# VectorE makes the negative pass ahead of its own sign in each step of a two-layer graph attention kernel

## The chip, the cores and the metric

The kernel runs on one core of a Trainium2 chip. The metric is the device time of one execution in microseconds (us), lower is better. The engines are TensorE (PE; PEld is its weight load), VectorE (DVE), ScalarE (ACT), GpSimd (POOL) and SyncE (SP), which here only issues DMAs.

## The reference

There are 4096 nodes with 128 features and an adjacency matrix `adj` of 4096 x 4096 with about one entry in a thousand set. Each layer adds an attention over the neighbours to its input. The second layer, which the change concerns, has four heads of 32 columns and leaky scores:

```python
h = (x @ W).reshape(N, H, D)
si = jnp.einsum('nhd,d->nh', h, a1)
sj = jnp.einsum('nhd,d->nh', h, a2)
e = si[:, :, None] + sj.T[None, :, :]
e = jnp.where(e > 0, e, ALPHA * e)
e = jnp.where(adj[:, None, :] > 0, e, NEG_INF)
attn = jax.nn.softmax(e, axis=-1)
out = jnp.einsum('nhm,mhd->nhd', attn, h).reshape(N, H * D)
```

After it come a normalisation with gamma and beta and the residual sum.

## The kernel before

The first layer takes the span up to about 250 us; in it adj is turned into a mask of bytes that stays in SBUF.

**Second layer.** exp of a leaky score is a product of a factor of the row and a factor of the neighbour, with one pair of factors where si + sj is positive and another where it is negative. So for each head the kernel needs two sums over neighbours: of those with a positive score, weighted with V of kind 0, and of those with a negative score, weighted with V of kind 1. V is kept as three bf16 parts of 33 columns (99 in all).

The work is cut into 8 units u0 to u7: unit u is head u // 2 and half c = u % 2 of the rows (16 row tiles). A unit has 8 groups g of 4 neighbour tiles, and each group has a slot, a buffer of 128 x 8192 bytes, of which there are four. What is done for a group:
- ScalarE writes the signs of si + sj for three of the four neighbour tiles of the slot (L400), VectorE for the fourth (`sign`, L868, "its own sign"). Both wait until the slot is free, that is until TensorE has done the negative sweep of four groups ago.
- VectorE's mask pass (L968) combines the signs with the adjacency mask, so that the slot holds 8-bit ones where there is an edge with positive score. It waits for `signs` of ScalarE and for `own_signs`.
- TensorE's positive sweep (L640), P(g): 64 pairs of weight load and matmul, slot times V of kind 0.
- VectorE's negative pass (L975) turns the slot into ones at the edges with negative score. It waits for `pos_done`, the end of P(g).
- TensorE's negative sweep N(g) (L640 too) with V of kind 1. Its end is `group_done`.

Every engine's order is written out by hand. TensorE's is P(g), N(g-1), P(g+1), N(g), over the edges of units too. VectorE's is in `unit`: in step g the mask pass of g, early hooks, the sign of g + 1, the negative pass of g - 1, late hooks. At the start of a unit it reduces the PSUM banks of kind 0 of the unit before (`reduce_banks`, L929, four operations, which wait for the end of P(7) of that unit), in step 1 as an early hook those of kind 1 (which wait for N(7)), and in steps 2 to 6, as early hooks, it makes the five steps of `combine` (L945 to L958) for the unit before. Late hooks prepare V of the next head (`v_weighted` L908, `v_remainder` L913, `v_low` L917): in units u1, u3 and u5 behind steps 3, 5 and 7, in u2, u4 and u6 behind steps 1, 3 and 5; in u0 behind steps 0, 2, 3 and 4. In u7 the late hooks of steps 6 and 7 are statistics for the last normalisation (L1023, L1026). Units u1 to u6 are run in a hardware loop of three turns with two units each. Behind u7 the last negative pass, the last reduces and combine, and the normalisation follow (the tail), with DMAs that fetch x1 and store the output.

Of the kernel before, what the change touches and what calls it, by code (L numbers as in the profile page):

```python
# [39 lines left out]
GROUPS = T // GT  # L40
# [27 lines left out]
def build(nc, x, adj, w_fc, w_fc_t, b_fc, w_att, w1, w1_t, a, gamma, beta, eye, si_rows, x1_dram, out):  # L68
    with ExitStack() as ctx:
# [618 lines left out]
        def _(dve):  # L688
# [87 lines left out]
            for step in range(6):  # L776
                if step < 4:
                    g = Hbuf[:, 8 * step:8 * step + 8]
# [5 lines left out]
                if 1 <= step < 5:  # L784
                    g = Hbuf[:, 8 * step - 8:8 * step]
# [73 lines left out]
            def sign(h, c, g):  # L859

                u = h * HALVES + c
                if not (isinstance(u, int) and u == 0 and g < SLOTS):
                    dve.wait_ge(group_done, u * GROUPS + (g - SLOTS + 1))
                if g == 0:
                    dve.wait_ge(sib_in[c], h * 16 + 16)
                t = g * GT + GT - 1
                bias = nsj[:, t, h:h + 1] if isinstance(h, int) else nsj[:, t, ds(h, 1)]
                dve.tensor_scalar(slots[g % SLOTS][:, :, GT - 1, :].bitcast(I8), sib[c].rearrange("p (t i) -> p t i", t=HT),  # L868
                                  bias, -1.0, ALU.is_lt, ALU.mult).then_inc(own_signs, 1)
# [49 lines left out]
            def reduce_banks(h, c, k):  # L919

                u = h * HALVES + c
                if k == 0 and not (isinstance(u, int) and u == 0):
                    dve.wait_ge(combine_step, u * COMBINE_STEPS)
                for b in range(BANKS):
                    if b < BANKS - 1:
                        dve.wait_ge(bank_done, u * (2 * BANKS - 2) + (k * (BANKS - 1) + b + 1))
                    else:
                        dve.wait_ge(group_done if k else pos_done, u * GROUPS + GROUPS)
                    dve.tensor_reduce(R[:, k, b * BANK_TILES:(b + 1) * BANK_TILES],  # L929
                                      ps[:, BANKS * k + b, 0:BANK_TILES * 3 * HW].rearrange("p (t k c) -> p t c k", t=BANK_TILES, k=3),  # L930
                                      X_AXIS, ALU.add).then_inc(reduced, 1)
# [29 lines left out]
            def mask_pass(h, c, g):  # L961

                u = h * HALVES + c
                m = mask[:, c * HT:(c + 1) * HT, g * GT:(g + 1) * GT, :].rearrange("p i j n -> p i (j n)").bitcast(U32)
                z = slots[g % SLOTS].rearrange("p i j n -> p i (j n)").bitcast(U32)
                dve.wait_ge(signs, (u * GROUPS + (g + 1)) * (GT - 1))
                dve.wait_ge(own_signs, u * GROUPS + (g + 1))
                dve.scalar_tensor_tensor(z, z, SIGN_FLIP, m, ALU.bitwise_xor, ALU.bitwise_and).then_inc(masks, 1)  # L968

            def negative_pass(h, c, g):  # L970

                u = h * HALVES + c
                z = slots[g % SLOTS].rearrange("p i j n -> p (i j n)").bitcast(U32)
                dve.wait_ge(pos_done, u * GROUPS + (g + 1))
                dve.tensor_scalar(z, z, SIGN_BITS, 1, ALU.bitwise_and, ALU.logical_shift_right).then_inc(negs, 1)  # L975

            def unit(h, c, early, late_hooks):

                u = h * HALVES + c
                for g in range(GROUPS):  # L980
                    if g == 0 and not (isinstance(u, int) and u == 0):
                        reduce_banks(*before(h, c), 0)
                    mask_pass(h, c, g)
                    for hook in early.get(g, ()):
                        hook()
                    if g + 1 < GROUPS:
                        sign(h, c, g + 1)
                    elif not (isinstance(u, int) and u == UNITS - 1):
                        sign(*after(h, c), 0)
                    if g:  # L990
                        negative_pass(h, c, g - 1)
                    elif not (isinstance(u, int) and u == 0):
                        negative_pass(*before(h, c), GROUPS - 1)
                    for hook in late_hooks.get(g, ()):
                        hook()

            def before(h, c):

                return (h, c - 1) if c else (h - 1, HALVES - 1)

            def after(h, c):

                return (h, c + 1) if c + 1 < HALVES else (h + 1, 0)
# [53 lines left out]
            for b in range(2):  # L1057
                v_low(0, b)
            unit(0, 0, {}, v_hooks(0, [(0, v_weighted, 2), (0, v_weighted, 3), (2, v_remainder, 2), (2, v_remainder, 3),
                                       (3, v_low, 2), (4, v_low, 3)]))  # L1060
            for s in range(2):
                dve.wait_ge(x1_out[s], 16 * (T // 2))
            dve.wait_ge(bd_ready, 2)
            with dve.Fori(0, H - 1) as h:
                unit(h, 1, early_hooks(h, 1), v_hooks(h + 1, [(3, v_weighted, 0), (5, v_remainder, 0), (5, v_weighted, 1), (7, v_low, 0),
                                                              (7, v_remainder, 1), (7, v_weighted, 2)]))
                unit(h + 1, 0, early_hooks(h + 1, 0), v_hooks(h + 1, [(1, v_low, 1), (1, v_remainder, 2), (1, v_weighted, 3), (3, v_low, 2),
                                                                      (3, v_remainder, 3), (5, v_low, 3)]))
# [48 lines left out]
```

## Time and profile before

| | |
|---|---|
| three runs | 687.49, 691.31, 691.12 us; median 691.12 |
| profiled execution | 689.46 us, its span 687.6 us |
| PE busy (whole span) | 584.0 us, 85% |
| DVE busy | 603.2 us, 88% |
| ACT busy | 515.8 us, 75% |
| u1 starts, u7 ends its last mask pass | 305.05, about 643.3 us |

The profiled execution is one run apart from the three. The span is the time between its first and last instruction. A unit is counted here from the first reduce of its step 0 to that of the next: 305.05 (u1), 354.57, 402.55, 453.61, 501.58, 550.31 and 598.28 (u7). In the timeline each line has its start, its duration, engine, line, operation and, in brackets, the time for which its engine was idle ahead of it and who ended that. A matmul line merges a run of matmuls without a gap.

### The profile page before, as it was taken

To read this page: it belongs to the slowest core of one execution; us is meant where nothing else is said; L and a number is where in the kernel's file an instruction comes from. 1 tells how busy PE (TensorE), PEld (TensorE's weight loads), DVE (VectorE), ACT (ScalarE), POOL (GpSimd) and SP (SyncE) were. 2 spreads that over 40 slices of the span, in tenths; PEclk is the share of its full clock that TensorE was granted. 3 is DMA by queue.
4 is the path that set the end of the run, shared out by engine and by line. 5 is a ranking of instruction groups with operands and counts; after the bars stand their busy time and mean duration, and the time that the engine had idled before them with its cause. 6 is when DMAs were issued, how large, how long until landed. Compare 5 with 4: busy or idle time off the path is not lost.

```text
span 687.6 us, 22846 instructions
## 1 busy us (share of the span) xinstructions
PE 584.0 (85%) x9440; PEld 499.6 (73%) x9440; DVE 603.2 (88%) x1058; ACT 515.8 (75%) x502; POOL 53.4 (8%) x107
## 2 busy tenths in 40 slices
PE   2769899999998927999988989988999989999900
PEld 2635555655665517998988989988999989999900
DVE  5899878787777657889999999999999999999965
ACT  3564435444443369999999998999999999999514
POOL 0001323122332210000000000000000000000000
PEclk9999999999999957999999999999999999999955
DMA  7983898998999511010020030020020120100032
GB/s 278 389 341 128 321 334 305 342 333 295 346 330 344 153 39 33 4 45 22 3 63 3 3 63 4 3 63 3 3 64 3 26 40 2 33 3 3 3 122 92
DMA packets 44111, 85.69 MB, mean 125 GB/s; under 512 B 3456, under 2 KB 25088, under 8 KB 44032
## 3 DMA queue, kind: packets, MB, share of 16 engines
q1 hardware_dynamic: 38704, 82.13, 35.1%
q10 hardware_dynamic: 5328, 2.36, 1.2%
q8 instruction: 67, 1.10, 0.6%
q14 instruction: 12, 0.10, 0.0%
HBM read 80.22 MB, written 4.26 MB: 123 GB/s over the span
## 4 chain that ended last, share of the span: by engine, by line
DVE 32%; PE 23%; DMA 20%; issue 13%; ACT 8%; DVEq 3%; ACTq 0%; SPq 0%
PE ps L640 20%; DMA arena<-in_adj 15%; ACT arena L400 6%; DVE arena L868 6%; DVE arena L968 5%; DVE mask L696 4%; DVE arena L975 2%; DVE arena L945 1%; DVE arena L929 1%; DMA mask<-in_b_fc 1%; DMA arena<-si_rows 1%; DVE mask L701 1%; PE ps L587 1%; DVE arena L908 1%; DMA out_rows<-late 1%
## 5 line engine op out<-in xcount | busy, mean ns | idle before, releaser
L640 PE MATMUL ps<-arena 128*128 128x99 bf16 x8192 | 372.4, 208 | 27.1 <-DVE arena L968 19.4
L640 PEld LDWEIGHTS ps<-arena 128*128 128x128 fp8e4 x8192 | 368.7, 97 | 30.9 <-issue 30.5
L400 ACT ACTIVATE arena<-arena,sj 128x2048 int8<-128x2048 f32 x192 | 366.5, 1988 | 7.5 <-PE ps L640 5.7
L587 PE MATMUL ps<-arena 128*128 128x388 bf16 x1024 | 178.7, 327 | 5.5 <-DVE arena L790 5.5
L968 DVE SCALAR_TENSOR_TENSOR arena<-arena,mask 128x2048 uint32<-128x2048 uint32 x64 | 146.2, 2284 | 8.3 <-ACT arena L400 8.3
L587 PEld LDWEIGHTS ps<-arena 128*128 128x128 fp8e4 x1024 | 100.0, 98 | 68.6 <-issue 6.3
L696 DVE TENSOR_SCALAR mask<-arena 128x1024 int32 (+1 forms) x108 | 76.9, 714 | 19.3 <-DMA arena<-in_adj 16.6
L868 DVE TENSOR_SCALAR arena<-arena 128x2048 int8<-128x2048 f32 x64 | 81.3, 1270 | 0.1
L975 DVE TENSOR_SCALAR arena<-arena 128x2048 uint32<-128x2048 uint32 x64 | 78.1, 1220 | 0.0
L351 ACT ACTIVATE arena<-mask 128x2048 int16 (+1 forms) x32 | 61.1, 1909 | 10.1 <-PE ps L587 4.0
L415 ACT ACTIVATE mv<-mv,eps 128x1 f32<-128x1 f32 x31 | 9.1, 295 | 75.9 <-DVE mv L818 75.9
L929 DVE TENSOR_REDUCE arena<-ps 128x132 f32<-128x396 f32 x64 | 34.0, 565 | 4.9 <-PE ps L640 2.3
L304 POOL TENSOR_TENSOR arena<-arena,beta_b 128x128 f32<-128x128 f32 x32 | 23.5, 736 | 181.5 <-DVE mv L818 170.3
L802 DVE TENSOR_REDUCE arena<-ps 128x129 f32<-128x387 f32 x32 | 17.8, 555 | 5.3 <-PE ps L587 5.3
L598 PE MATMUL ps<-consts,arena 128*128 128x128 f32 x32 | 9.9, 310 | 11.6 <-DVE arena L823 11.4
L316 POOL TENSOR_TENSOR h_sum<-h_sum,hfeat 128x132 f32<-128x132 f32 x32 | 18.6, 583 | 12.2 <-ACT hfeat L434 9.2
L598 PEld LDWEIGHTS ps<-consts,arena 128*128 128x128 f32 x32 | 4.5, 140 | 19.9 <-DVE arena L823 18.9
L500 ACT ACTIVATE std<-agg,eps 128x4 f32<-128x4 f32 x8 | 2.3, 294 | 21.4 <-DVE agg L1026 21.4
L432 ACT ACTIVATE late<-ps 128x4 f32 (+1 forms) x32 | 5.6, 176 | 15.3 <-PE ps L602 8.8
L814 DVE SCALAR_TENSOR_TENSOR arena<-arena,mv,hfeat 128x128 f32<-128x128 f32 x32 | 11.3, 352 | 6.0 <-issue 5.1
L602 PE MATMUL ps<-arena 128*128 128x136 f32 x64 | 13.5, 293 | 3.5 <-ACT arena L422 3.5
L602 PEld LDWEIGHTS ps<-arena 128*128 128x128 f32 x64 | 11.6, 196 | 6.1 <-ACT arena L422 4.1
(110 smaller groups left out, 351.7 us busy)
## 6 DMA issues: line engine op xcount, KB each, us to landing
arena<-in_adj SPq DMA_DIRECT2D x108, 512.0 KB, 5.1
mask<-in_adj SPq DMA_DIRECT2D x5, 2048.0 KB, 21.4
arena<-si_rows SPq DMA_DIRECT2D x8, 1024.0 KB, 9.2
hfeat<-in_x SPq DMA_DIRECT2D x4, 512.0 KB, 5.8
x_rows<-arena ACTq DMA_DIRECT2D x32, 64.0 KB, 4.2
late<-x_rows SPq DMA_DIRECT2D x6, 256.0 KB, 2.9
out_rows<-late SPq DMA_DIRECT2D x6, 256.0 KB, 3.2
arena<-x_rows SPq DMA_DIRECT2D x2, 256.0 KB, 3.7
```

The lines of the kernel that those rows point to most:

```text
L304: pool.tensor_tensor(x1_beta[:, s], x1[:, s], beta_b[:, :], ALU.add).then_inc(x1_plus, 1)
L316: pool.tensor_tensor(h_sum[:, :], h_sum[:, :], src, ALU.add).then_inc(h_summed, 1)
L351: act.activation(ring[:, s].rearrange("p b c -> p (b c)").bitcast(I16), src.bitcast(I16), ACT.Copy).then_inc(in_ring, 1)
L400: act.activation(slots[g % SLOTS][:, :, j, :].bitcast(I8), sib[c].rearrange("p (t i) -> p t i", t=HT), ACT.Sign, bias=bias).then_inc(signs, 1)
L587: ins = pe.matmul(acc[s][:, 0:G_COLS], ring[:, s, j].bitcast(FP8), G[:, j, :], start=(j == 0), stop=(j == T - 1))
L602: pe.matmul(psF[s][:, 0:D + 2 * H], hT[:, s], w1_aug, start=True, stop=True).then_inc(feat_ps, 1)
L640: ins = pe.matmul(ps[:, BANKS * k + b, at:at + 3 * HW], slots[g % SLOTS][:, i, j, :].bitcast(FP8), V[:, g * GT + j, k, :], start=(g == 0 a ...
L696: dve.tensor_scalar(dst.bitcast(I8), stage[:, q, :], 0.0, float(EDGE), ALU.is_gt, ALU.mult).then_inc(compared, 1)
L868: dve.tensor_scalar(slots[g % SLOTS][:, :, GT - 1, :].bitcast(I8), sib[c].rearrange("p (t i) -> p t i", t=HT), bias, -1.0, ALU.is_lt, ALU. ...
L929: dve.tensor_reduce(R[:, k, b * BANK_TILES:(b + 1) * BANK_TILES], ps[:, BANKS * k + b, 0:BANK_TILES * 3 * HW].rearrange("p (t k c) -> p t ...
L968: dve.scalar_tensor_tensor(z, z, SIGN_FLIP, m, ALU.bitwise_xor, ALU.bitwise_and).then_inc(masks, 1)
L975: dve.tensor_scalar(z, z, SIGN_BITS, 1, ALU.bitwise_and, ALU.logical_shift_right).then_inc(negs, 1)
```

## The change

In `unit` of VectorE the block with the negative pass moves ahead of the block with the sign, in every step of every unit. Step g is then: mask pass of g, early hooks, negative pass of g - 1, sign of g + 1, late hooks. The two write different slots. Step 0 of u0 has no negative pass and step 7 of u7 no sign; both keep what they had. Nothing else changes.

```diff
                     for hook in early.get(g, ()):
                         hook()
+                    if g:
+                        negative_pass(h, c, g - 1)
+                    elif not (isinstance(u, int) and u == 0):
+                        negative_pass(*before(h, c), GROUPS - 1)
                     if g + 1 < GROUPS:
                         sign(h, c, g + 1)
                     elif not (isinstance(u, int) and u == UNITS - 1):
                         sign(*after(h, c), 0)
-                    if g:
-                        negative_pass(h, c, g - 1)
-                    elif not (isinstance(u, int) and u == 0):
-                        negative_pass(*before(h, c), GROUPS - 1)
                     for hook in late_hooks.get(g, ()):
                         hook()
```

## Rows read from the trace of the kernel before

**Rows 1.** Windows by unit: length, then busy of PE, PEld, DVE, ACT, POOL.

```profile
453.61:501.58 47.97, 44.23 (x979) 43.62 (x976) 47.83 (x48) 47.28 (x30) 0.00 (x0) 1.00 0.07 17
501.58:550.31 48.73, 48.17 (x1079) 47.93 (x1076) 48.26 (x51) 48.24 (x28) 0.00 (x0) 1.00 0.12 30
...
598.28:646.83 48.55, 47.99 (x1075) 47.75 (x1072) 47.76 (x72) 41.91 (x25) 0.00 (x0) 1.00 0.03 8
```

**Rows 2.** Waits, 290 to 680 us: total, times, longest.

```profile
PE ps L640 <- DVE arena L968: 9.6, 10, 1.8
...
PE ps L640 <- DVE arena L975: 4.2, 10, 0.6
```

**Rows 3.** Timeline of DVE, last step of u4, first two of u5.

```profile
497.05 2.29 DVE L968 SCALAR_TENSOR_TENSOR arena<-arena,mask 128x2048 uint32<-128x2048 uint32 x1
499.25 1.28 DVE L868 TENSOR_SCALAR arena<-arena 128x2048 int8<-128x2048 f32 x1
500.45 1.22 DVE L975 TENSOR_SCALAR arena<-arena 128x2048 uint32<-128x2048 uint32 x1
501.58 2.60 DVE L929 TENSOR_REDUCE arena<-ps 128x132 f32<-128x396 f32 x4
504.11 2.28 DVE L968 SCALAR_TENSOR_TENSOR arena<-arena,mask 128x2048 uint32<-128x2048 uint32 x1
...
510.84 2.28 DVE L929 TENSOR_REDUCE arena<-ps 128x132 f32<-128x396 f32 x4
```

**Rows 4.** Timeline of DVE: four reduces at the start of u6.

```profile
550.31 1.99 DVE L929 TENSOR_REDUCE arena<-ps 128x132 f32<-128x396 f32 x4
```

**Rows 5.** Timeline of DVE: two steps of the combine in the tail.

```profile
663.90 1.33 DVE L945 TENSOR_TENSOR arena<-arena 128x528 f32<-128x528 f32 x2
665.27 0.71 DVE L947 TENSOR_TENSOR arena<-arena 128x528 f32<-128x528 f32 x1
```

**Rows 6.** Timeline of DVE in u4: a combine step beside others.

```profile
476.68 0.70 DVE L947 TENSOR_TENSOR arena<-arena 128x528 f32<-128x528 f32 x1
477.30 1.28 DVE L868 TENSOR_SCALAR arena<-arena 128x2048 int8<-128x2048 f32 x1
...
480.86 2.28 DVE L968 SCALAR_TENSOR_TENSOR arena<-arena,mask 128x2048 uint32<-128x2048 uint32 x1
```

**Rows 7.** Timeline of DVE in u0.

```profile
289.15 2.29 DVE L968 SCALAR_TENSOR_TENSOR arena<-arena,mask 128x2048 uint32<-128x2048 uint32 x1 [0.44 <-ACT arena L400]
```

**Rows 8.** Timeline of PE, u4, u5 and u7.

```profile
458.06 8.70 PE L640 MATMUL ps<-arena 128*128 128x99 bf16 x192 [1.80 <-DVE arena L968]
467.12 3.02 PE L640 MATMUL ps<-arena 128*128 128x99 bf16 x64 [0.35 <-DVE arena L975]
471.13 3.00 PE L640 MATMUL ps<-arena 128*128 128x99 bf16 x64 [0.99 <-DVE arena L968]
474.70 31.74 PE L640 MATMUL ps<-arena 128*128 128x99 bf16 x704 [0.57 <-DVE arena L975]
506.64 8.71 PE L640 MATMUL ps<-arena 128*128 128x99 bf16 x192 [0.20 <-DVE arena L968]
...
612.41 40.11 PE L640 MATMUL ps<-arena 128*128 128x99 bf16 x896 [0.35 <-DVE arena L975]
```

**Rows 9.** Chain that ended last, PE's pieces in u4.

```profile
474.70 11.59 PE ps L640 x256
486.31 20.13 PE ps L640 x448
```

**Rows 10.** Timeline of DVE, end of u7.

```profile
636.23 1.27 DVE L868 TENSOR_SCALAR arena<-arena 128x2048 int8<-128x2048 f32 x1
...
641.01 2.26 DVE L968 SCALAR_TENSOR_TENSOR arena<-arena,mask 128x2048 uint32<-128x2048 uint32 x1
...
646.47 0.38 DVE L1026 BATCH_NORM_AGGREGATE agg<-stats 128x2 f32<-128x6 f32 x4
646.83 1.23 DVE L975 TENSOR_SCALAR arena<-arena 128x2048 uint32<-128x2048 uint32 x1
```

## The prediction

> **What bounds the kernel now.** I read the windows by unit first. A unit is one head and one half of the rows; u0 to u7 follow each other. In them the reader is to see two engines almost full at once: in u4 VectorE is busy 47.83 of 47.97 us and TensorE 44.23, in u5 they have 48.26 and 48.17 of 48.73, in u7 47.76 and 47.99 of 48.55 [rows 1]. The list of waits then says who follows whom: TensorE stands 9.6 us for the mask pass (L968) and 4.2 us, in ten pieces, for the negative pass (L975) [rows 2]; no wait of VectorE in front of L975 is listed at all. So from u1 on VectorE's queue sets the pace and TensorE runs close behind it. In u0 it is different: VectorE stands before its mask pass for ScalarE's signs, 0.44 us at the least before one of seven masks [rows 7].
>
> The timeline of VectorE gives the step. In the last step of u4 the mask pass starts at 497.05, the sign at 499.25, the negative pass at 500.45, the next operation at 501.58 [rows 3]: spacings of 2.20, 1.20 and 1.13 us. Each operation starts some 0.08 us before the one ahead of it has ended (497.05 + 2.29 = 499.34 against 499.25). None of them needs what the one directly ahead wrote.
>
> TensorE's timeline gives its side. It does P(g), then N(g-1), a sweep of 64 matmuls each, 3.0 us after a wait and 20.13 / 7 = 2.876 us in a run [rows 8, 9]. In an even unit it waits 0.35 us for negative pass 0 at 467.12 and 0.57 us for negative pass 1 at 474.70 [rows 8].
>
> **The change, part by part.** No instruction is added or removed; two of VectorE's queue change places in every step, and no DMA is passed. Three things follow.
>
> First, the negative pass is ready 1.2 us sooner, by one sign. That removes TensorE's waits for it. What is late next is the mask, which comes no sooner. N(0) of u4 would start at once, and TensorE would then wait for mask 2 by 0.35 us longer. N(1) would start 0.57 us sooner, when P(2) ends at 471.13 + 3.00 = 474.13; but P(4) comes three sweeps later, and mask 4 ends at 480.86 + 2.28 = 483.14 [rows 6], to which the start of TensorE adds 0.25 (504.11 + 2.28 = 506.39 to 506.64) [rows 3, 8]: 483.39. TensorE itself was free at 474.70 + 3 x 2.876 = 483.33, and its first four sweeps took 11.59, not 11.50 [rows 9]. The mask already decides there, so the 0.57 us is eaten. I take the gain at nothing. Its other end is all 4.2 us of these waits [rows 2], true only if TensorE alone set the end.
>
> Second, the sign now stands directly ahead of the mask pass of the next step, which reads the slice that this sign wrote and waits for its semaphore. Before, the negative pass filled that place. No row shows a sign directly followed by its mask. The nearest rows are the combine in the tail, where each step waits for the one directly ahead: it starts 665.27 - (663.90 + 1.33) = 0.04 us after the end [rows 5]. The same operation followed by something independent is overtaken by 477.30 - (476.68 + 0.70) = -0.08 us [rows 6]. So a wait of this kind costs 0.04 + 0.08 = 0.12 us. Bounds: nothing, if the semaphore costs no time at this length; 0.25 + 0.08 = 0.33 us if it costs what a handover from VectorE to TensorE does. I take 0.12, the row of the same engine.
>
> On this the Trainium skill, page "VectorE: DVE Perf Modes", section "The DRAIN you can't avoid", says otherwise: eight copies take the same time with a semaphore after each as with one at the end, so that a semaphore costs nothing extra. By that page this change costs 0 instead of 0.12 us a step; the tail's rows speak against it, though with other operations.
>
> How many steps pay? A step with a late hook does not, since the hook lies between sign and mask: g = 3, 5, 7 in odd units up to u5, g = 1, 3, 5 in even ones, g = 6, 7 in u7. Step 7 never does (the reduce of the next unit follows). Step 0 runs into the reduce of step 1, which waits for TensorE anyway: in u5 it starts at 510.84 and takes 2.28 us [rows 3], against 1.99 for four reduces that wait for nothing [rows 4], which leaves 0.29 us to swallow 0.12. In u0 at least 0.44 us of waiting covers it [rows 7].
> - u1, u3, u5: g = 1, 2, 4, 6 pay, all on VectorE's own path: 3 x 4 x 0.12 = 1.44.
> - u2, u4, u6: g = 2, 4, 6. At their end the reduce waits for TensorE: P(7) ends at 486.31 + 6 x 2.876 = 503.57, one reduce later the mask starts at 504.11 [rows 3, 9]. TensorE's run starts at mask 4, ahead of which only g = 2 lies; the other two vanish in that wait. 3 x 0.12 = 0.36.
> - u7: g = 1 to 5: 5 x 0.12 = 0.60. Here both engines end together: P(7) ends at 612.41 + 12 x (40.11 / 14) = 646.79 [rows 8], VectorE is through its statistics at 646.47 + 0.38 = 646.85 and makes the last negative pass at 646.83 [rows 10]. With the change VectorE is there at 647.4, while mask 7 (641.01 + 2.26 + 0.60, plus 0.25) lets P(7) end at 644.12 + 2.87 = 646.99. VectorE decides; all 0.60 counts.
>
> Sum: 1.44 + 0.36 + 0.60 = 2.4 us, twenty steps in all.
>
> Third, the negative pass waits for P(g-1) and the sign is now queued behind it; behind the sign stands the mask, and TensorE waits for that. The pass starts 1.2 us sooner, so I looked for the place with least room: step 6 of u7, where it would start near 636.23 [rows 10] and P(5), the eighth sweep, ends at 612.41 + 8 x 2.865 = 635.33 [rows 8]. 0.9 us remain. Cost: nothing.
>
> **Against what.** The profiled execution took 689.46 us, its span 687.6 with 1.86 around it. The sum on it gives 691.9. It lies between the three other runs (687.49, 691.12, 691.31), so I put 2.4 us on the mean of all four, 689.8: 692.2 us. On the median of three alone it would be 693.5.
>
> **The rivals.**
> - The handover costs nothing: spacing stays 1.2 us between sign and mask, and the time stays 689.8. For it: the overlap of 0.08 us holds between all passes of 2048 columns, and no pair of these passes was seen with a wait. Against it: the tail [rows 5]. This is also what the page's rule gives.
> - TensorE is the bound and its waits for the negative pass go: 689.8 - 4.2 = 685.6. For it: TensorE is busy 48.17 of 48.73 in u5 [rows 1]. Against it: VectorE has no idle time to give up, and mask 4 holds TensorE back.
> - Slower: the handover takes 0.33 us. Place: between sign and mask, the same twenty steps; 20 x 0.33 = 6.6, so 696.4. It is over 1% (6.9 us) from 0.345 a step on. For it: this price is paid between engines; a queue with two waits and a loop's register might pay it too. Against it: 0.12 in the tail.
> - VectorE stands at L975 because TensorE is late: it needs a lag of 0.9 us beyond now in u7, 1.4 in u4 (P(6) ends at 486.31 + 4 x 2.876 = 497.8, the pass would start at 499.25). Too small a chance to be priced apart.
>
> **How the numbers follow.** Forecast (+1 to +4 us) 0.55; costs nothing 0.22; TensorE's waits return 0.12; dear handover 0.09; the rest 0.02. The likeliest gives 692.2. About 1% is what a measurement of this kernel can tell from no change. The range goes down to 687.0, over the costless case and half of the gain, and up to 697.0, over the dear one. Over 1% from 691.12 lies outside nearly all cases: faster 0.04, within 1% 0.89, slower 0.07.
>
> **What would show it.** In VectorE's timeline of the changed kernel, L868 to L968 directly behind it should be spaced 1.28 + 0.04 = 1.32 us and L975 to L868 1.13; a step without hooks 4.65 us instead of 4.53. TensorE's waits for L975 should be gone and those for L968 longer by about as much. Odd units u3 and u5 should grow by 0.5 us, even ones by 0.1. If the spacing is 1.2, the second point is wrong; if VectorE shows idle time before L975, the third is; if even units shrink, the first is.

## The result and the profile after

The changed kernel takes 697.38 us (median of 8 runs, 694.88 to 700.27) against 690.8 us (median of 8 runs of before, 687.49 to 694.45). The ratio is 1.0095, with a 95% interval of 1.0062 to 1.0128: slower by some 6.6 us, where 692.2 was forecast and the range ended at 697.0. The profiled execution of the changed kernel took 698.85 us with a span of 697.1 us, so the two traces lie 9.4 us apart, more than the medians.

The windows by unit of the changed kernel, u1 to u7 (columns as in [rows 1]: length, then busy time of PE, PEld, DVE, ACT and POOL; then the granted clock, DMA share and GB/s):

```profile
304.36:354.73 50.37, 48.05 (x1065) 47.44 (x1063) 48.69 (x50) 50.37 (x30) 0.00 (x0) 1.00 0.12 30
354.73:404.91 50.18, 45.79 (x982) 45.30 (x979) 48.45 (x49) 47.41 (x29) 0.00 (x0) 0.97 0.07 17
404.91:458.12 53.21, 50.14 (x1075) 49.53 (x1073) 48.71 (x50) 48.67 (x29) 0.00 (x0) 0.97 0.12 29
458.12:508.16 50.04, 45.65 (x982) 45.16 (x979) 48.46 (x49) 47.04 (x29) 0.00 (x0) 0.97 0.07 16
508.16:557.11 48.95, 48.33 (x1075) 47.86 (x1073) 48.43 (x51) 48.68 (x29) 0.00 (x0) 1.00 0.14 30
557.11:607.14 50.03, 45.64 (x982) 45.15 (x979) 48.45 (x48) 47.04 (x29) 0.00 (x0) 0.97 0.09 21
607.14:656.04 48.90, 47.88 (x1068) 47.51 (x1066) 47.97 (x72) 41.06 (x25) 0.00 (x0) 1.00 0.03 8
```

The lengths before, from the unit starts in the table of before, were 49.52, 47.98, 51.06, 47.97, 48.73, 47.97 and 48.55 us. The units grew by 0.85, 2.20, 2.15, 2.07, 0.22, 2.06 and 0.35 us. The forecast had the odd ones grow by 0.5 and the even ones by 0.1; it is the even ones and u3 that carry the loss, and in these the clock column reads 0.97 and not 1.00.

VectorE's timeline of the changed kernel, step 7 of u4 and the first steps of u5, beside [rows 3]:

```profile
503.62 2.29 DVE L968 SCALAR_TENSOR_TENSOR arena<-arena,mask 128x2048 uint32<-128x2048 uint32 x1
505.83 1.22 DVE L975 TENSOR_SCALAR arena<-arena 128x2048 uint32<-128x2048 uint32 x1
506.96 1.28 DVE L868 TENSOR_SCALAR arena<-arena 128x2048 int8<-128x2048 f32 x1
508.16 2.03 DVE L929 TENSOR_REDUCE arena<-ps 128x132 f32<-128x396 f32 x4
...
512.30 1.22 DVE L975 TENSOR_SCALAR arena<-arena 128x2048 uint32<-128x2048 uint32 x1
513.43 1.28 DVE L868 TENSOR_SCALAR arena<-arena 128x2048 int8<-128x2048 f32 x1
514.82 2.29 DVE L968 SCALAR_TENSOR_TENSOR arena<-arena,mask 128x2048 uint32<-128x2048 uint32 x1
517.03 2.08 DVE L929 TENSOR_REDUCE arena<-ps 128x132 f32<-128x396 f32 x4
```

With a reduce behind it the sign still has its 1.20 us (506.96 to 508.16). With its own mask behind it the spacing is 514.82 - 513.43 = 1.39 us. Between u1 and u7 there are 33 such pairs; it is 1.38 to 1.39 in 32 of them, and 1.57 in step 0 of u1, where the mask also waits for ScalarE; before, all 56 signs had 1.11 to 1.20 behind them. A handover costs 0.19 us, not 0.12. No idle time is shown in front of L975 anywhere, so the third point of the forecast held.

TensorE's timeline of the changed kernel, at the start of u3 and around that of u4, beside [rows 8]:

```profile
409.38 1.54 PE L640 MATMUL ps<-arena 128*128 128x99 bf16 x31 [0.20 <-DVE arena L968]
413.36 26.84 PE L640 MATMUL ps<-arena 128*128 128x99 bf16 x554 [2.44 <-issue]
...
448.76 11.56 PE L640 MATMUL ps<-arena 128*128 128x99 bf16 x256 [0.38 <-DVE arena L968]
462.57 13.01 PE L640 MATMUL ps<-arena 128*128 128x99 bf16 x256 [2.25 <-DVE arena L968]
477.10 11.83 PE L640 MATMUL ps<-arena 128*128 128x99 bf16 x256 [1.51 <-DVE arena L968]
```

The "issue" line in it is a stall: TensorE stood for 2.44 us in the middle of N(7) and waited for nothing that the profile shows. The kernel before has it in the same place, shorter:

```profile
411.25 7.40 PE L640 MATMUL ps<-arena 128*128 128x99 bf16 x161 [2.10 <-issue]
```

The wait for mask 0 of u4 was 1.80 us and is 2.25. Behind it four sweeps take 13.01 us, where the same count takes 11.56 ahead of it. The windows of 1 us over this place (columns: length, busy time of PE and matmuls, granted clock, DMA share, GB/s) show why:

```profile
460.50:461.50 1.00, 0.00 (x0) 1.00 0.47 133
461.50:462.50 1.00, 0.00 (x0) 0.90 0.62 139
462.50:463.50 1.00, 0.93 (x12) 0.50 0.02 5
463.50:464.50 1.00, 1.00 (x15) 0.50 0.08 16
464.50:465.50 1.00, 1.00 (x15) 0.50 0.00 0
465.50:466.50 1.00, 1.00 (x23) 0.90 0.00 0
466.50:467.50 1.00, 1.00 (x27) 1.00 0.00 0
```

From 462.5 the granted clock is 0.50: TensorE runs at the lower of its two levels, 1.2 in place of 2.4 GHz, with 15 matmuls in a window of 1 us instead of 27. It had been idle for 2.25 us before. That comes at the worst place: VectorE waits for N(7) of the unit before in the reduces of step 1. The same is to be seen in u2 and u6. The list of waits has both sides of it:

```profile
PE ps L640 <- DVE arena L968: 16.0, 17, 2.2
...
DVE arena L929 <- PE ps L640: 6.6, 6, 3.0
```

In the kernel before, the second line read:

```profile
DVE arena L929 <- PE ps L640: 2.3, 2, 1.8
```

VectorE's waits for TensorE at the reduces were 2.3 us before and are 6.6; TensorE's waits for the mask rose from 9.6 to 16.0 [rows 2], and those for L975 are gone from the list, as forecast.

### The profile page after: what moved, and what is told of

Read it like the earlier page. It is cut to its first block, busy times and chain, and to the rows that moved or that the text cites. A ratio compares the mean times of both kernels' runs of the same rounds, so it can differ in the third digit from the quotient of the medians.

```text
span 697.1 us, 22846 instructions
## 1 busy us (share of the span) xinstructions
PE 590.7 (85%) x9440; PEld 505.3 (72%) x9440; DVE 605.7 (87%) x1058; ACT 516.3 (74%) x502; POOL 52.8 (8%) x107
## 4 chain that ended last, share of the span: by engine, by line
DVE 40%; DMA 20%; PE 17%; issue 12%; ACT 8%; DVEq 3%; ACTq 0%; SPq 0%
DMA arena<-in_adj 15%; PE ps L640 14%; DVE arena L968 8%; DVE arena L868 7%; ACT arena L400 6%; DVE arena L975 6%; DVE mask L696 4%; DVE arena L929 2%; DVE arena L945 1%; DMA mask<-in_b_fc 1%; DMA arena<-si_rows 1%; DVE mask L701 1%; PE ps L587 1%; DMA out_rows<-late 1%; DVE arena L908 1%
## 5 line engine op out<-in xcount | busy, mean ns | idle before, releaser
L640 PE MATMUL ps<-arena 128*128 128x99 bf16 x8192 | 378.3, 209 | 30.8 <-DVE arena L968 25.8
L640 PEld LDWEIGHTS ps<-arena 128*128 128x128 fp8e4 x8192 | 374.3, 98 | 35.0 <-issue 34.6
L587 PEld LDWEIGHTS ps<-arena 128*128 128x128 fp8e4 x1024 | 100.4, 98 | 68.3 <-issue 6.3
L975 DVE TENSOR_SCALAR arena<-arena 128x2048 uint32<-128x2048 uint32 x64 | 77.6, 1213 | 0.0
```

The lines of the kernel that those rows point to most:

```text
L587: ins = pe.matmul(acc[s][:, 0:G_COLS], ring[:, s, j].bitcast(FP8), G[:, j, :], start=(j == 0), stop=(j == T - 1))
L640: ins = pe.matmul(ps[:, BANKS * k + b, at:at + 3 * HW], slots[g % SLOTS][:, i, j, :].bitcast(FP8), V[:, g * GT + j, k, :], start=(g == 0 a ...
```

## The experiments

Each run had one profiled execution beside its others; all statements on single units, stalls and clock falls below are from that one. All ratios are against runs of the kernel before on the same chip; the kernels of the first group shared one median of before (691.39 us), those of the second 690.18, of the third 690.47; the last had 691.45.

| run | median us | ratio to before, 95% interval |
|---|---|---|
| changed kernel | 697.38 | 1.0095 (1.0062 to 1.0128) |
| e1 combine between | 695.05 | 1.0055 (1.0031 to 1.0078) |
| e2 filler | 691.62 | 1.0001 (0.9979 to 1.0024) |
| e3 both | 688.17 | 0.9955 (0.9935 to 0.9976) |
| e5 one wait | 704.11 | 1.018 (1.0141 to 1.0219) |
| e4 before with filler | 692.0 | 1.0028 (1.0003 to 1.0052) |
| e7 filler at P(2) | 694.59 | 1.0056 (1.0033 to 1.0079) |
| e8 before with idle time | 695.93 (695.76 without one of 700.81, which its ratio leaves out) | 1.0085 (1.0053 to 1.0117) |
| e9 order in hook steps only | 691.07 | 1.0011 (0.9988 to 1.0033) |
| e10 load later | 692.88 | 1.0056 (1.0028 to 1.0085) |
| e11 before with load later | 687.0 | 0.9952 (0.9928 to 0.9977) |
| e12 e3 with load later | 685.88 | 0.9941 (0.9917 to 0.9965) |
| e13 handover only | 688.74 | 0.9973 (0.995 to 0.9995) |

**e1, something between sign and mask.** In the changed kernel, the early hooks of steps 2 to 6 (the combine) are moved behind the sign.

```diff
-                    for hook in early.get(g, ()):
+                    for hook in early.get(g, ()) if g < 2 else ():
                         hook()
...
                         sign(*after(h, c), 0)
+                    for hook in early.get(g, ()) if g >= 2 else ():
+                        hook()
```

> The changed kernel, but from step 2 on the combine step stands behind the sign instead of ahead of the negative pass, so in steps 2 to 6 something independent lies between a sign and the mask pass that needs it. Theory 1 (half of the loss is this handover, 0.19 us a step in the trace of the changed kernel): L868 to its next operation is 1.20 again in steps 2 to 6, three such steps leave u1, u3, u5 and four leave u7, and 2.5 us come back: 694.9. If the idle time of TensorE ahead of u2, u4 and u6 falls from 2.25 us to about 2.05 and its clock then no longer falls, another 4.5 us come back: 690.4. Rival (the negative pass ahead of the sign costs by itself, whatever stands where): stays at 697.4.

695.05 us, as theory 1 has it without the clock. VectorE's timeline in u4 shows the sign followed by the combine at 1.20 and that by the mask:

```profile
474.32 1.28 DVE L868 TENSOR_SCALAR arena<-arena 128x2048 int8<-128x2048 f32 x1
475.52 1.32 DVE L945 TENSOR_TENSOR arena<-arena 128x528 f32<-128x528 f32 x2
476.76 2.28 DVE L968 SCALAR_TENSOR_TENSOR arena<-arena,mask 128x2048 uint32<-128x2048 uint32 x1
```

The idle time ahead of u2, u4 and u6 fell to 2.05 us. In the profiled execution the clock still fell at u4 and u6 and not at u2: u4 and u6 took 49.6 us, u2 47.98. So the clock was neither kept in all three places nor lost in all three, and the 2.3 us that came back are handovers and part of the clock together.

**e2, filler.** TensorE gets 16 additional matmuls ahead of P(0) of even units, on the identity matrix, into columns of PSUM bank 7 that no one reads.

```diff
+FILL = 16
...
+            def filler():
+
+                for _ in range(FILL):
+                    pe.matmul(ps[:, 7, 396:495], ident[:, 0:32].bitcast(FP8), ident[:, 0:50].bitcast(BF16)[:, 0:99],
+                              start=False, stop=True, skip_group_check=True)
+
             def unit(u):
 
+                if u % 2 == 0:
+                    filler()
```

> The changed kernel with 16 additional matmuls of TensorE (some 0.7 us, on constants, into PSUM columns that nobody reads) ahead of P(0) of u2, u4 and u6, where TensorE is idle for 2.25 us. Theory 2 (the other half of the loss is the clock: after this idle time TensorE is granted 0.50 for some 3 us in each of the three units, which makes N(7) and the reduces of kind 1 late by 1.5 us): clock 1.00 there, idle 1.5, u2, u4 and u6 shorter by 1.5 us each, 4.4 us back: 693.0. Rival (N(7) is late for another reason, such as instructions that come late): TensorE still takes 10.5 us from mask 0 to the end of the reduces, time 697.4 or more by the filler.

691.62 us, 1.4 us better than expected. TensorE's timeline at u4, the filler and then the four sweeps:

```profile
456.99 0.87 PE L665 MATMUL ps<-consts 128*128 128x99 bf16 x16
459.39 11.56 PE L641 MATMUL ps<-arena 128*128 128x99 bf16 x256 [1.54 <-DVE arena L977]
```

The idle time is 1.54 us, the clock stays at 1.00, and four sweeps take 11.56 us. u2, u4 and u6 are 48.56 us long each. Work that computes nothing makes the kernel faster. The rest of the gain lies in u3: 48.95 us against 53.21, since its stall (2.44 us "issue" above) is gone as well. That confounds the two, which is what e4 and e7 are for.

**e3, both edits.**

> Both edits: combine behind the sign from step 2 on, and the 16 filler matmuls. If theories 1 and 2 are both right and add up, both losses are gone but for the two handovers in steps 0 and 1: 690.5, the time before. If only the handover counted: 694.9; if only the clock: 693. If neither: 697.4.

688.17 us, 2.3 below the expected value and below the kernel before. From e2 to e3 only the handovers in steps 2 to 6 go: 3.45 us by the medians of the same group, 3.2 by the ratios (the expectation of e1 had 2.5). In e3 every negative pass is made ahead of the sign, and still u2, u4 and u6 take 47.99, 47.99 and 48.00 us and u3 and u5 48.75 and 48.87, like the undisturbed units of before (47.97 and 48.73). So for VectorE the new order costs nothing where something independent lies behind the sign.

**e5, one wait.** From u1 on VectorE waits for `signs` ahead of its own sign, so that the mask pass waits for `own_signs` alone.

```diff
+                if not (isinstance(u, int) and u == 0):
+                    dve.wait_ge(signs, (u * GROUPS + (g + 1)) * (GT - 1))
                 t = g * GT + GT - 1
...
-                dve.wait_ge(signs, (u * GROUPS + (g + 1)) * (GT - 1))
+                if isinstance(u, int) and u == 0:
+                    dve.wait_ge(signs, (u * GROUPS + (g + 1)) * (GT - 1))
                 dve.wait_ge(own_signs, u * GROUPS + (g + 1))
```

> The changed kernel, but from u1 on the wait for ScalarE's three signs is made ahead of VectorE's own sign, so that the mask pass waits for one semaphore (own_signs) in place of two. In the changed kernel 0.10 us lie between the end of a sign and its mask, against 0.04 in the tail, where one semaphore is waited for. Theory (the second wait costs the 0.06 us): the gap becomes 0.04, the spacing 1.32, and some 20 steps give 1.2 us back: 696.2. Rival (0.10 us is what this pair of operations takes): spacing stays 1.38, time 697.4.

The size was right and the time was not: 704.11 us, the slowest of all. VectorE's timeline around the start of u4:

```profile
457.61 1.29 DVE L870 TENSOR_SCALAR arena<-arena 128x2048 int8<-128x2048 f32 x1 [0.88 <-ACT arena L400]
...
465.98 1.28 DVE L870 TENSOR_SCALAR arena<-arena 128x2048 int8<-128x2048 f32 x1
467.29 2.29 DVE L971 SCALAR_TENSOR_TENSOR arena<-arena,mask 128x2048 uint32<-128x2048 uint32 x1
```

The sign ends at 467.26 and the mask starts at 467.29: 0.03 us, near the 0.04 of the tail [rows 5], against 0.10 with two waits. So the second wait costs 0.07 us a step. But the sign for the next unit now waits for ScalarE (0.88 us here, 5.0 us in four places of the list of waits), mask 0 comes later, TensorE is idle for 3.15 us ahead of u2, u4 and u6, and the clock falls in all three; in u4 four sweeps take 14.35 us, in the other two 13.16.

**e4, the filler alone.** The kernel before with the filler of e2.

> The kernel before with the same 16 filler matmuls ahead of P(0) of u2, u4 and u6. In the trace of before its clock does not fall in these three places, so if the filler acts through the clock alone the time stays at 691. But in both kernels with the filler the stall of 1.9 to 2.4 us that TensorE has in N(7) at the start of u3 was gone; if the filler removes it (by moving the instructions that follow, or by chance), 2.3 us fall away: 689. The difference to the changed kernel with filler (691.6) is then the handover without the clock: 2.5 us, or 0.6 if the stall stays.

692.0 us: no gain, rather a small loss (ratio 1.0028, the interval from 1.0003 to 1.0052), and u3 keeps a stall of 1.83 us. So the filler by itself does not remove the stall, and where the clock does not fall it brings nothing. In its profiled execution another stall of 1.09 us ("issue") stands in P(0) of u2, just after the transfer that runs at the start of this unit has ended, and u2 takes 49.23 us instead of 47.98.

The last sentence of the expectation missed. With the stall still there, the new order with the filler (e2) should have been 0.6 us slower than the old order with it (e4). It is 0.4 us faster by the medians and 1.9 by the ratios. In the profiled executions this adds up: e4 pays 1.25 us in u2 and 2.1 in u3 for stalls that e2 does not have there, about as much as e2 pays for its handovers. That it is so in the other executions is not shown.

**e7, the filler elsewhere.** As e2, but ahead of P(2) of even units.

> The changed kernel with the same 16 filler matmuls, but in u2, u4 and u6 they stand ahead of P(2), where TensorE waits for 1.5 us, so that the idle time of 2.25 us ahead of P(0) stays. Clock theory: u2, u4 and u6 keep their 50.1 us, with 0.50 granted at their start; if the stall in u3 goes with the filler all the same, 695, if not 697. Rival (the filler helps because more instructions move something else, wherever they stand): 691.6, as with the filler ahead of P(0).

694.59 us, near the 695 of the clock theory. TensorE's timeline, P(0) of u4 and of u6:

```profile
455.70 11.56 PE L641 MATMUL ps<-arena 128*128 128x99 bf16 x256 [2.25 <-DVE arena L977]
...
553.54 13.16 PE L641 MATMUL ps<-arena 128*128 128x99 bf16 x256 [2.25 <-DVE arena L977]
```

Both were preceded by 2.25 us of idle time; the four sweeps took 11.56 us in the one and 13.16 in the other. So behind the same idle time the clock may fall or not. This execution was the fastest of the twelve; u3's stall was gone in it. Against e2, which has the same instructions in another place, the clock costs 3.0 us by the medians and 3.8 by the ratios, if the stall is as rare in the other executions of both.

**e8, idle time alone.** The kernel before, with its order, and two small operations of VectorE ahead of mask 0 of even units.

```diff
                         reduce_banks(*before(h, c), 0)
+                        if c == 0:
+                            for dst in (mean_w, w_aug[:, 0:D]):
+                                dve.tensor_tensor(dst, gamma_b[:, :], beta_b[:, :], ALU.add)
                     mask_pass(h, c, g)
```

> The kernel before, with its order kept, and two additional operations of VectorE (128 columns each, 0.42 us together) ahead of mask 0 of u2, u4 and u6. TensorE's idle time there becomes 1.80 + 0.42 = 2.2 us. Clock theory: the clock falls as in the changed kernel, and each of the three units grows by 0.42 + 1.5 us; 5.8 in all: 697. Rival (a late mask costs no more than its lateness): 3 x 0.42 = 1.3 us: 692.6.

The median is 695.93 us: 0.42 us in three places cost 5.6 us by the medians without the outlier and 5.9 by the ratio, near the 5.8 of the clock theory and far from 1.3. TensorE's timeline, P(0) to P(1) of u4 and of u6:

```profile
455.79 8.70 PE L640 MATMUL ps<-arena 128*128 128x99 bf16 x192 [2.21 <-DVE arena L968]
...
553.39 10.30 PE L640 MATMUL ps<-arena 128*128 128x99 bf16 x192 [2.21 <-DVE arena L968]
```

The profiled execution, the fastest of the seven (689.68 us), had the fall in one place of three: 10.30 us instead of 8.70. Its u2 and u4 are 0.4 us longer than before, u6 2.0. The next five lie between 694.36 and 696.91.

**e9, the new order without a handover.**

Here `negative` and `own_sign` are the two blocks of the change, made into functions.

```diff
...
+                    for f in (negative, own_sign) if g in late_hooks or g == GROUPS - 1 else (own_sign, negative):
+                        f()
```

> The new order only where something independent follows the sign: in steps with a late hook and in step 7; the old order elsewhere. So no sign stands directly ahead of its mask. If all loss begins with the handover (its own time, and the longer idle time of TensorE to which it leads): 691, as before, with TensorE idle for 1.8 us ahead of u2, u4 and u6. Rival (the negative pass made sooner lets TensorE run ahead and idle longer, and so costs clock without any handover): idle over 2 us there and 695.

691.07 us, ratio 1.0011: no loss. P(0) of u6 in TensorE's timeline:

```profile
555.67 11.56 PE L640 MATMUL ps<-arena 128*128 128x99 bf16 x256 [1.83 <-DVE arena L968]
```

The idle time is 1.83 us (1.76 to 1.83 in the three units), and the clock holds in these. So the negative pass made sooner is harmless in the steps where e9 makes it sooner. That all of the loss begins with the handover is more than e9 shows. It keeps the old order in step 1, and TensorE still waits 0.35 us for negative pass 0 at the start of u3 and u5, as before. Of the 0.45 us by which the idle time grew in the changed kernel, 0.19 are one handover between mask 6 of the odd unit and mask 0 of the next (13.70 us apart instead of 13.51). For the rest TensorE stands at mask 6 for 0.38 us, where it was late for it before. Handovers make that mask later, but the missing 0.35 us make TensorE sooner as well: in u5 of before, mask 6 comes 34.60 us behind mask 0, and TensorE needs 34.85 us from P(0) to P(6) with this wait, so some 34.5 without it. By this estimate the earlier negative pass alone would bring TensorE to a stand at mask 6 and lengthen the idle time to about 2.0 us. e1, whose handovers stand in steps 0 and 1 only, has 2.05 us and two falls. No run makes every negative pass sooner without any handover, so the expectation's rival stays open for the clock; for VectorE's own path e3 rules it out.

**The executions that were not profiled.** The mean granted clock of the whole execution, first layer included, is on record for every one, and it tells whether the profiled ones are typical. Its median is 0.957 for the kernel before in each of the four groups, 0.952 for the changed kernel, 0.953 for e1 and e8, 0.954 for e7 and 0.952 for e10. Of the kernels with the filler ahead of P(0) of even units, e2, e3, e12 and e13 have 0.958 to 0.960 and e4 0.9565; e9 has 0.959. Between e7 and e2 the missing part of the clock, (1 - mean) times the span, is 31.9 against 28.3 us: 3.6 us, beside the 3.0 to 3.8 us of their times. So the clock falls are not a feature of the profiled executions alone.

**e10 and e11, the load.** In the kernel before, u3's stall ends at 411.25, 10.8 us after the load of si that was issued at 400.46; such a load takes 8.4 to 9.9 us to land. Both kernels issue the loads two masks later.

```diff
-                    sp.wait_ge(masks, (h * HALVES + (c - 1)) * GROUPS)
+                    sp.wait_ge(masks, (h * HALVES + (c - 1)) * GROUPS + 2)
```

> The changed kernel, but each load of si for u2 to u7 (1 MB, some 9.5 us) is issued two masks later, so that it no longer runs while TensorE makes P(0) and N(7) of the next unit. Theory 3 (TensorE's stall in N(7) of u3, 2.44 us there, and its fall of the clock, some 4 us in all, are instructions that come late behind this load): no stall over 1 us at the start of u3, u3 as long as u5, 697.4 - 4 = 693.5. Rival (the stall belongs to this place of the program and not to the load, or it appears where the load is now): 697.

> The kernel before with the load two masks later. Theory 3: its own stall of 2.10 us in u3 goes, 691 - 2.3 = 688.7, and the difference to the changed kernel with the same edit is what handover and clock cost without the stall, 3.4 to 8 us. Rival: 691.

692.88 and 687.0 us. The times are near theory 3, the traces are its rival's. TensorE's timeline of e11 at the start of u3, and windows of 2 us over it (columns as above):

```profile
404.18 8.70 PE L640 MATMUL ps<-arena 128*128 128x99 bf16 x192 [0.20 <-DVE arena L968]
413.24 4.17 PE L640 MATMUL ps<-arena 128*128 128x99 bf16 x90 [0.36 <-DVE arena L975]
419.58 33.25 PE L640 MATMUL ps<-arena 128*128 128x99 bf16 x742 [2.16 <-issue]
```

```profile
410.00:412.00 2.00, 2.00 (x50) 1.00 0.85 164
412.00:414.00 2.00, 1.64 (x38) 1.00 1.00 140
414.00:416.00 2.00, 2.00 (x49) 1.00 0.45 82
416.00:418.00 2.00, 1.42 (x32) 1.00 0.40 120
418.00:420.00 2.00, 0.42 (x10) 1.00 0.00 0
420.00:422.00 2.00, 2.00 (x50) 1.00 0.03 8
```

The start of u3 is clean (192 matmuls in 8.70 us). The load was issued at 408.63, and moves data in the windows up to 418; the stall of 2.16 us now ends at 419.58. So it follows the load. There it is mostly swallowed: u3 takes 49.56 us instead of 51.06. Another one of 2.21 us had appeared in u5 (51.21 us).

u1 shows the same in more kernels. The load that is issued during its first steps is moved by the edit too (the expectation of e12 says that it is not). In nine profiled executions with the load in its old place it is issued at 300.65 to 304.99 and the stall ends 9.8 to 10.7 us later; in the four with the later load it is issued at 310.86 to 314.53 and the stall ends 10.8 to 11.1 us later. (e5 has none there.) So the stall goes with the load. That instructions of TensorE come late behind it is the reading that fits; no run showed the instruction's own transfer waiting.

e10's time is near the expected one for another reason. Its stalls are 2.11, 3.06 and 2.50 us, in u1, u3 and u6, and u3 takes 51.30 us and not the 48.94 of its u5, as theory 3 asked for. What it gained is in u2 and u4, with 48.59 and 48.58 us instead of 50.18 and 50.04: the stall now falls in the middle of the unit ahead, TensorE runs late from there on, is idle for only 0.69 and 0.66 us ahead of their P(0), and the clock holds. Ahead of u6 it is idle for 2.25 us, and the clock falls.

**e12 and e13.**

> Combine behind the sign, filler ahead of P(0) of even units, and the load two masks later. In the version without the later load there was no stall left in u3 (688.2), so theory 3 gives no more than the stall of u1 (1.3 us, whose load is not moved by this edit): 688. If the load meets the instructions somewhere new: above 689.

685.88 us, the fastest: 0.59% below the kernel before, though not apart from e11, which needs one changed line.

> The changed kernel with both cures, the filler ahead of P(0) of u2, u4 and u6 and the load two masks later, and with its order of negative pass and sign kept in every step. Clock and stall are then out, and the difference to the kernel before with the later load (687.0) is the handover alone. By the spacings of the trace (1.38 in place of 1.19 us, twenty steps on the path, less what the waits of the reduces absorb, some 0.6 in each even unit and 0.8 in each odd one) it is 3.4 to 3.8 us: 690.6. Rival (the handover is hidden behind TensorE after all, and clock and stall were all of the loss): 687.

688.74 us, halfway between the two values. The windows by unit, u2 to u6:

```profile
352.88:401.44 48.56, 45.98 (x1022) 45.47 (x1019) 48.14 (x48) 48.46 (x30) 0.00 (x0) 1.00 0.11 25
401.44:450.37 48.93, 48.31 (x1075) 47.85 (x1073) 48.41 (x50) 48.92 (x29) 0.00 (x0) 1.00 0.12 24
450.37:498.94 48.57, 44.90 (x998) 44.41 (x995) 48.15 (x49) 47.04 (x29) 0.00 (x0) 1.00 0.11 24
498.94:547.88 48.94, 48.18 (x1075) 47.83 (x1073) 48.42 (x50) 48.19 (x29) 0.00 (x0) 1.00 0.12 24
547.88:596.46 48.58, 44.91 (x998) 44.42 (x995) 48.16 (x49) 47.62 (x29) 0.00 (x0) 1.00 0.15 30
```

In these units the clock is 1.00 and no stall counts (u1, not shown, has one of 1.84 us and takes 49.02 us). Against undisturbed units of before (47.98, 47.97 and 47.97 for the even ones, 48.73 for u5), the even ones are longer by 0.58 to 0.61 us, the odd ones by 0.2. The expectation had 0.6 and 0.8; the 0.8 was wrong for u3 and u5, since the wait at their start had been there to swallow most of it. Against e11 the handover alone is worth 0.0021 by the ratios (0.9973 against 0.9952), 1.5 us, and 1.7 by the medians, half of what was expected. The intervals are as wide as that, and e11 still pays for stalls: in its profiled execution u3 is 0.8 and u5 2.5 us longer than an undisturbed odd unit. So the unit lengths, and not these two times, carry the price of the handover.

## Why the prediction was wrong

The direction and the path were right: VectorE sets the pace, it has no room for more time per step, and the sign directly ahead of its mask costs time. The sum of 2.4 us was too small, since two of its terms were mis-sized and a third was not there. The account by the two profiled executions, from the unit lengths above:

- **"So a wait of this kind costs 0.04 + 0.08 = 0.12 us."** It costs 0.19. The row I took, the combine in the tail, waits for one semaphore; the mask pass waits for two. e5 shows the gap of 0.03 us with one; by its spacing of 1.31 us the 0.12 was right for one semaphore. The same twenty steps at 0.19 would have given 3.8 us. Found are 0.85 in u1, 0.22 in u5, 0.35 in u7, 0.6 in each even unit (e13) and 0.2 in u3, together 3.4 us. e2 to e3 gives 3.2 to 3.45 us for the handovers of steps 2 to 6; the changed kernel to e1 gives 2.3 us by the medians and 2.8 by the ratios (0.0040), in which some of the clock is contained. For u7 the prediction had 0.60 us; it found 0.35, since u7 too begins with a reduce that had waited.
- **"The other two vanish in that wait."** Half right, and in the wrong unit. The wait of the reduces behind u2, u4 and u6 went from 2.60 [rows 3] to 2.03 us; the even units show their full 0.6, and the odd ones, which begin with that reduce, get it back.
- **"I take the gain at nothing", on the waits for the negative pass.** Right for VectorE's path, as e3 shows. But in the same paragraph I wrote that TensorE would wait longer for its masks, and priced that at nothing too. The idle time ahead of the even units went from 1.80 to 2.25 us, and behind such an idle time the clock can fall. That is the missing term, and the step that failed: 2.20 + 2.07 + 2.06 us in u2, u4 and u6, less 3 x 0.6 of handover, so 4.5 us in the profiled execution, and 3 to 4 us in the medians (e2 against e7). e8 makes it out of idle time alone, e2 takes it away. How much of the longer idle time is the handover's and how much the earlier negative pass's stays open (e9).
- **The stall in u3**, in the trace of before 2.1 us of "issue" in N(7), did not stand in the prediction at all. It became 2.44 us, and the clock fell behind it as well: 2.15 - 0.2 = 1.95 us of the difference between the two profiled executions. It follows the load of si (e10 and e11), and in e2, e3, e7, e12 and e13 it is not seen in u3; in e4, with the filler in the old order, it is. What makes it come or go in these was not tried.

3.4 + 4.5 + 1.95 = 9.9 us, less 0.7 us by which u1 started sooner, and 0.3 us more behind u7: the 9.4 us, but for rounding, between the profiled executions. The medians lie closer (6.6). That neither clock nor stall costs its full price in every execution would explain it; single units are known from the profiled ones only.

Of the rivals, the one that named the time (696.4, handover at 0.33) had the place right and the price wrong; the time came out near it by luck, because the clock filled the gap. Of its two reasons the second wait was one (0.07 us, e5). The loop's register was not: in u7, which stands outside the loop, the spacing is 1.38 to 1.39 us too. That the handover costs nothing, which the section "The DRAIN you can't avoid" of the Trainium skill's page "VectorE: DVE Perf Modes" would give, is refuted for an operation that waits for the one directly ahead: 1.39 against 1.20 us. The section does not say whether its copies wait for the semaphore; no run here leaves out a semaphore that nobody directly behind waits for, so that case is not tested here. TensorE as the bound fell with the changed kernel itself: its waits for the negative pass are gone and no unit is shorter.

## What to carry to other kernels

Where an engine is full and its queue is in order, keep something independent between an operation and the one that waits for it; count the semaphores that the waiting one waits for, since the second one costs too. When a step is costed at nothing because it only lengthens another engine's idle time, ask of TensorE what its clock does behind that idle time, and who needs the first sweeps after it. A trace of one execution shows a clock fall or a stall as if it were certain; the same idle time in other places and kernels (e7, e8) shows that it is a chance.

## What was unexpected of the hardware

- TensorE's granted clock fell to 0.50 behind some idle times of 2.05 to 2.25 us ahead of P(0) and not behind others: the changed kernel in three of three places, e1 in two of three, e7 and e8 in one of three, e10 in the one that it has. Behind 1.83 us or less ahead of P(0) no profiled execution showed it (1.80 us in the kernel before, 1.76 to 1.83 in e9), and behind 3.15 us (e5) it fell in three of three. Behind stalls of 1.83 to 3.06 us inside N(7) or a later sweep it fell in seven of fourteen, the shortest of them 1.87 us (e9). A fall makes four sweeps 1.45 to 1.6 us longer, in one place of e5 2.8.
- The same 0.9 us of matmuls without use, made in the gap ahead of P(0) in place of the one ahead of P(2) in three units, took 3 us or more off the time (e2 against e7).
- A second semaphore on a waiting operation of VectorE costs 0.07 us when the last one comes from the operation directly ahead (1.38 against 1.31 us), although no wait for the first is listed at these places.
